# The gate travels inside the scattered rows, and the routing stretch is reordered, in a transformer layer with a mixture of experts

**Trace summary.** How to read it: one execution, slowest core, us unless ns; L and a number is a source line. 1 busy time by engine, 2 the same in 40 slices (tenths; PEclk the granted TensorE clock), 3 DMA queues, 4 the chain that set the end, 5 groups by cost and what they waited for, 6 DMA issues and landing times.

```text
span 1056.1 us, 16138 instructions
## 1 busy us (share of the span) xinstructions
PE 1028.1 (97%) x5570; PEld 720.2 (68%) x5570; DVE 726.8 (69%) x1206; ACT 551.9 (52%) x970; POOL 545.2 (52%) x309
## 2 busy tenths in 40 slices
PE   5999999999999999999999999999999999999996
PEld 5877556465564655545545568788899999998884
DVE  4549877878788788887888568723666666663164
ACT  3321565656666566665665663512455666663116
POOL 2200688988888988889888863173000000004500
PEclk9999999999999999999999999999999999999998
DMA  8945441444316253241353456372477777775604
GB/s 266 321 127 154 111 100 51 103 109 120 101 51 156 56 134 86 60 121 32 90 180 110 140 160 199 92 212 60 111 213 222 213 228 222 233 211 109 96 1 159
DMA packets 162181, 145.74 MB, mean 138 GB/s; under 512 B 42481, under 2 KB 125681, under 8 KB 161856
## 3 DMA queue, kind: packets, MB, share of 16 engines
q1 hardware_dynamic: 154720, 128.62, 43.8%
q0 software_dynamic: 6656, 15.93, 5.4%
q10 hardware_dynamic: 736, 0.30, 0.1%
HBM read 84.70 MB, written 35.67 MB: 114 GB/s over the span
## 4 chain that ended last, share of the span: by engine, by line
PE 89%; DVE 4%; DMA 2%; ACT 2%; issue 1%; SPq 0%; ACTq 0%; DVEq 0%
PE bank L829 20%; PE bank L987 13%; PE bank L1000 12%; PE bank L935 12%; PE bank L1137 10%; PE bank L923 8%; PE bank L1045 4%; PE bank L895 3%; PE bank L1012 3%; PE bank L836 2%; DVE mx L1648 1%; DMA raw<-in_L_ffn_W_dram 1%; PE bank L1114 1%; DMA lora_c<-in_L_attn_Ao_dram 1%; PE bank L868 1%
## 5 line engine op out<-in xcount | busy, mean ns | idle before, releaser
L1377 ACT ACTIVATE prob<-bank 128x512 f32<-128x512 f32 x512 | 290.1, 597 | 188.0 <-PE bank L987 180.0
L1648 DVE TENSOR_REDUCE mx<-bank 128x1 f32<-128x512 f32 x512 | 325.0, 679 | 75.4 <-PE bank L935 72.3
L758 POOL TENSOR_TENSOR psum<-psum,prob 128x1024 f32<-128x1024 f32 x156 | 366.8, 2392 | 0.0
L987 PE MATMUL bank<-Qs,Ks 97*128 97x512 f32 x512 | 208.7, 423 | 0.9 <-DMA Qs<-mrow 0.9
L935 PE MATMUL bank<-Ks,Qs 96*128 96x512 f32 x512 | 184.6, 405 | 2.9 <-DVE mx L1648 1.3
L987 PEld LDWEIGHTS bank<-Qs,Ks 97*128 97x128 f32 x512 | 94.2, 188 | 106.2 <-ACT prob L1377 74.3
L1000 PE MATMUL bank<-prob,V 128*32 128x512 f32 x1024 | 131.4, 602 | 0.0
L935 PEld LDWEIGHTS bank<-Ks,Qs 96*128 96x128 f32 x512 | 97.0, 189 | 49.3 <-DVE mx L1648 21.9
L808 POOL DMA_DIRECT2D oe_d<-oe_sb x16 | 8.7, 546 | 228.6 <-ACT oe_sb L1514 227.6
L758 POOL TENSOR_TENSOR psum<-prob,prob 128x1024 f32<-128x1024 f32 x32 | 76.1, 2399 | 62.7 <-ACT prob L1377 33.6
L923 PE MATMUL bank<-xThi,Wsl 128*128 128x512 f32 x256 | 98.4, 396 | 0.8 <-DVE plane_klo L1638 0.8
(11 more groups left out here) (257 smaller groups left out, 2075.7 us busy)
## 6 DMA issues: line engine op xcount, KB each, us to landing
raw<-in_L_ffn_W_dram SPq DMA_DIRECT2D x120, 256.0 KB, 3.6
Ks<-plane_khi SPq DMA_DIRECT2D x64, 128.0 KB, 2.5
Qs<-plane_qhi SPq DMA_DIRECT2D x64, 128.0 KB, 2.3
raw<-in_L_ffn_sw_dram SPq DMA_DIRECT2D x30, 256.0 KB, 4.0
xin<-in_L_attn_x_dram SPq DMA_DIRECT2D x16, 256.0 KB, 5.8
v_d<-v_sb POOLq DMA_DIRECT2D x16, 256.0 KB, 3.6
Ks<-plane_klo SPq DMA_DIRECT2D x32, 128.0 KB, 2.6
Qs<-plane_qlo SPq DMA_DIRECT2D x32, 128.0 KB, 2.3
```

What stands on the lines that cost most here:

```text
L758: po.tensor_tensor(psum[:, pr], (prob[0] if kc == 1 else psum)[:, pr], prob[kc % RING][:, pr], ALU.add).then_inc(sem("sum_done"), 1)
L987: nc.tensor.matmul(score_at(v, i), Ks[v.b][0:97, hh, kc * P:(kc + 1) * P], Qs[v.b][0:97, hh, v.hf * HALF:(v.hf + 1) * HALF], start=True, s ...
L1377: ACTV(prob[kc % RING][:, hh, :], score_at(v, i), ACT.Exp, scale=SCALE).then_inc(sem("exp_done"), 1)
L1648: ins = RED(mx[(hf + ahead) % 2][:, 4 * hh + qt, part:part + 1], src, AX.X, ALU.max)
```

**Timings so far.**

| | before |
|---|---|
| time, median of 3 runs | 1057.06 us (1056.27 to 1057.72) |
| the profiled execution's own time | 1057.72 us |
| its span in the profile | 1056.1 us |
| TensorE busy | 1028.1 us (97%) |
| VectorE busy | 726.8 us (69%) |
| ScalarE busy | 551.9 us (52%) |
| GpSimd busy | 545.2 us (52%) |
| TensorE in the 416 us from 640 us on | 403.8 us busy, of the 12.2 us idle 10.4 in the last 11 us |
| mean granted clock of TensorE | 0.996 |

**Reference program.**

```python
probs = jax.nn.softmax(xt @ Wg, axis=-1)
eidx = jnp.argmax(probs, axis=-1)
gate = jnp.take_along_axis(probs, eidx[:, None], 1)[:, 0]
oh = jax.nn.one_hot(eidx, E, dtype=jnp.int32)
pos = (jnp.cumsum(oh, axis=0) * oh).sum(-1) - 1
keep = pos < C
flat = jnp.where(keep, eidx * C + pos, E * C)
xd = jnp.zeros((E * C, d), x.dtype).at[flat].set(xt, mode='drop')
xd = xd.reshape(E, C, d)
h = jax.nn.silu(jnp.einsum('ecd,edh->ech', xd, W1)) * jnp.einsum('ecd,edh->ech', xd, W3)
oe = jnp.einsum('ech,ehd->ecd', h, W2).reshape(E * C, d)
out = jnp.take(oe, jnp.minimum(flat, E * C - 1), axis=0)
out = out * (gate * keep.astype(x.dtype))[:, None]
shared = jax.nn.silu(xt @ sw1) * (xt @ sw3) @ sw2
return (out + shared).reshape(b, sl, d)
```

**Change tried.** The scattered row grows from 512 to 514 floats, and the gate, the reciprocal of the softmax's sum, is written straight into the two floats behind each token's row; the row scatter carries it. The separate gate array, its 16 scatters, its zeroing and its load are gone. ScalarE copies the gate of each loaded slot tile into one of four columns of `gate_sb`, and the next slot load waits for ScalarE (`xd_hi`) and not for TensorE (`xd_t`). Beside this the order changes: `logits(1)` moves from behind `project(12)` to behind the loop, tile 15 is transposed into bank 4 in place of bank 7, a wait for evicted logits goes, and the three conversions `FIRST[0]` move on ScalarE and VectorE from before to behind the routing. Buffers of the early stage are laid out anew to make room. The whole diff:

```diff
@@ -45,6 +45,7 @@
 KC = L // P
 E = 8
 CAP = T // E
+ROW = D + 2
 F = 704
 FC = 6
 FTAIL = F - 5 * P
@@ -257,8 +258,7 @@
     wt_d = nc.dram_tensor("wt_d", [4, 2, P, DC, D], F32).ap()
     v_d = nc.dram_tensor("v_d", [T, D], F32).ap()
     attn_d = nc.dram_tensor("attn_d", [2, D, T], F32).ap()
-    xd_d = nc.dram_tensor("xd_d", [E * CAP, D], F32).ap()
-    gate_d = nc.dram_tensor("gate_d", [E * CAP, 1], F32).ap()
+    xd_d = nc.dram_tensor("xd_d", [E * CAP, ROW], F32).ap()
     oe_d = nc.dram_tensor("oe_d", [E * CAP, D], F32).ap()
     x_rows = x.rearrange("b l d -> (b l) d")
     out_rows = out.rearrange("b l d -> (b l) d")
@@ -315,21 +315,25 @@
 
 
     early = Arena(nc, region, small_at - V_BYTES)
-    rows_a = early("rows_a", [P, NT // 2, D], F32)
+    rows_a = early("rows_a", [P, NT // 2, ROW], F32)
     freed = early.at
-    at = [[early(f"at{i}{s}", [P, DC, P], FR) for s in ("hi", "lo")] for i in range(4)]
-    wo = [early(f"wo{s}", [P, DC, D], FR) for s in ("hi", "lo")]
-    xr = [early(f"xr{i}", [P, D], F32) for i in range(4)]
-    early_end = early.at
-    bo_bc = early("bo_bc", [P, D], F32)
+    at = [[early(f"at{i}hi", [P, DC, P], FR)] for i in range(4)]
+    for i in range(3):
+        at[i].append(early(f"at{i}lo", [P, DC, P], FR))
     wg_raw = early("wg_raw", [P, DC, E], F32)
     st6 = early("st6", [P, NT, 6], F32)
     mv = early("mv", [P, NT, 2], F32)
     ln_v, ln_s, ln_r, ln_t, ln_scale, ln_shift = (early(f"ln_{n}", [P, NT], F32) for n in ("v", "s", "r", "t", "scale", "shift"))
+    early.at = region + 2 * HG * L * 4
+    wo = [early(f"wo{s}", [P, DC, D], FR) for s in ("hi", "lo")]
+    xr = [early(f"xr{i}", [P, D], F32) for i in range(4)]
+    at[3].append(early("at3lo", [P, DC, P], FR))
+    early_end = early.at
+    bo_bc = early("bo_bc", [P, D], F32)
     mid = Arena(nc, small_at - V_BYTES, overlay)
     raw2 = [mid(f"raw2_{i}", [P, D], F32) for i in range(2)]
     r3 = {n: mid(f"r3_{n}", [P, NT, E], F32) for n in ("lg", "d", "ex", "c", "oh", "s0", "s1", "io")}
-    r2 = {n: mid(f"r2_{n}", [P, NT], F32) for n in ("mx", "sm", "gate", "em", "ps", "keep", "flat", "t")}
+    r2 = {n: mid(f"r2_{n}", [P, NT], F32) for n in ("mx", "sm", "em", "ps", "keep", "flat", "t")}
     tri = mid("tri", [P, P], BF16)
     allone = mid("allone", [P, P], BF16)
     oh_bf = mid("oh_bf", [P, NT, E], BF16)
@@ -337,14 +341,15 @@
     st2 = mid("st2", [P, NT, 6], F32)
     mv2 = mid("mv2", [P, NT, 2], F32)
     ln2_v, ln2_s, ln2_r, ln2_t, ln2_scale, ln2_shift = (mid(f"ln2_{n}", [P, NT], F32) for n in ("v", "s", "r", "t", "scale", "shift"))
-    gate_sb = mid("gate_sb", [P, E * CAP // P], F32)
-    wide = Arena(nc, overlay, sum_at)
-    rows_b = wide("rows_b", [P, NT // 2, D], F32)
+    gate_sb = mid("gate_sb", [P, 4], F32)
+    wide = Arena(nc, overlay, sum_at + 4 * NT // 2 * (ROW - D))
+    rows_b = wide("rows_b", [P, NT // 2, ROW], F32)
     w13 = [[wide(f"w13_{c}{s}", [P, 2, DC, P], FR) for s in ("hi", "lo")] for c in range(2)]
-    late = Arena(nc, sum_at, nc.sbuf_usable_end)
+    late = Arena(nc, wide.at, nc.sbuf_usable_end)
     raw13 = [late(f"raw13_{i}", [P, 2, DC, P], F32) for i in range(2)]
     w13 += [[late(f"w13_{c}{s}", [P, 2, DC, P], FR) for s in ("hi", "lo")] for c in (2, 3)]
-    xdi = [late(f"xdi{i}", [P, D], F32) for i in range(2)]
+    xdi_pair = late("xdi", [P, 2, ROW], F32)
+    xdi = [xdi_pair[:, i] for i in range(2)]
     late_at = late.at
     w13 += [[late(f"w13_{c}{s}", [P, 2 if c < FC - 1 else 1, DC, P], FR) for s in ("hi", "lo")] for c in (4, 5)]
     gate = Arena(nc, late_at, late.at)
@@ -355,7 +360,7 @@
     sa = [ffn(f"sa{i}", [P, 512], F32) for i in range(2)]
     hid = [[ffn(f"hid{i}{s}", [P, 512], FR) for s in ("hi", "lo")] for i in range(2)]
     oe_sb = [ffn(f"oe_sb{i}", [P, D], F32) for i in range(2)]
-    last_hid = xdi[0][:].bitcast(FR)
+    last_hid = xdi[0][:, 0:D].bitcast(FR)
 
     block = ctx.enter_context(nc.Block())
 
@@ -368,9 +373,13 @@
     def f32(ap):
         return ap.bitcast(F32)
 
+    def rows_gate(t):
+
+        return (rows_a if t < NT // 2 else rows_b)[:, t % (NT // 2)]
+
     def rows(t):
 
-        return (rows_a if t < NT // 2 else rows_b)[:, t % (NT // 2)]
+        return rows_gate(t)[:, 0:D]
 
     def a_bank(n):
 
@@ -389,7 +398,7 @@
 
     def x1_bank(t):
 
-        return bank[(2, 3, 5, 6, 7)[t % 5] if t < NT // 2 else (2, 5, 2, 5, 4, 5, 3, 7)[t - NT // 2]]
+        return bank[(2, 3, 5, 6, 7)[t % 5] if t < NT // 2 else (2, 5, 2, 5, 4, 5, 3, 4)[t - NT // 2]]
 
     def o_bank(t):
 
@@ -561,10 +570,15 @@
 
             if i == 0:
                 sp.wait_ge(sem("zeros"), 1)
-                sp.dma_start(gate_d.rearrange("(p n) o -> p (n o)", p=P), zeros[:, 0:E * CAP // P]).then_inc(sem("gate_zero"), 16)
-            n = E * CAP // P // len(ZERO_HALVES)
-            sp.dma_start(xd_d.rearrange("(p n) (a b) -> p (n a) b", p=P, a=8)[:, i * n * 8:(i + 1) * n * 8, :],
-                         zeros[:].unsqueeze(1).to_broadcast([P, n * 8, D // 8])).then_inc(sem("xd_zero"), 16)
+            width = D // 8
+            total = E * CAP // P * ROW // width
+            n = total // len(ZERO_HALVES)
+            flat = xd_d.rearrange("(p n) d -> p (n d)", p=P)
+            sp.dma_start(flat[:, i * n * width:(i + 1) * n * width].rearrange("p (a b) -> p a b", b=width),
+                         zeros[:].unsqueeze(1).to_broadcast([P, n, width])).then_inc(sem("xd_zero"), 16)
+            if i == 0:
+                rest = flat[:, n * len(ZERO_HALVES) * width:]
+                sp.dma_start(rest, zeros[:, 0:rest.shape[1]]).then_inc(sem("xd_zero"), 16)
 
         def load_wo():
 
@@ -662,8 +676,8 @@
                 r = value(e * CAP + j * P)
                 if not (isinstance(e, int) and e == 0):
                     turned = value(e * 2 + (j - 1))
-                    sp.wait_ge(sem("xd_t"), turned)
-                sp.dma_start(xdi[j][:], xd_d[bass.ds(r, P), :]).then_inc(sem(f"xd_ld{j}"), 16)
+                    sp.wait_ge(sem("xd_hi"), turned)
+                sp.dma_start(xdi[j], xd_d[bass.ds(r, P), :]).then_inc(sem(f"xd_ld{j}"), 16)
 
         def expert_weights(e):
 
@@ -674,9 +688,6 @@
             sp.wait_ge(sem(f"scat{i}"), 16 * 4)
         load_slots(0)
         load_set(W1[0], W3[0], W2[0], FC, in_set[3:])
-        sp.wait_ge(sem("gate_put"), 16 * NT)
-        sp.dma_start(gate_sb[:], gate_d.rearrange("(n p) o -> p (n o)", p=P),
-                     allow_slow_non_contiguous=True).then_inc(sem("gate_ld"), 16)
         load_slots(1)
         load_set(W1[0], W3[0], W2[0], FC, own)
         with sp.Fori(1, E - 1) as e:
@@ -788,18 +799,13 @@
         po.wait_ge(sem("y_done"), NT)
         po.memset(f32(w2[1][0:FTAIL, FC - 1]), 0.0).then_inc(sem("w2_zero"), 1)
         po.wait_ge(sem("w2_zero"), 1)
-        po.wait_ge(sem("xd_zero"), 16 * len(ZERO_HALVES))
+        po.wait_ge(sem("xd_zero"), 16 * (len(ZERO_HALVES) + 1))
         po.wait_ge(sem("routed"), 1)
         for t in range(NT):
             po.indirect_dma_start(out=xd_d, out_offset=bass.IndirectOffsetOnAxis(ap=sidx[:, t:t + 1], axis=0),
-                                  in_=rows(t), in_offset=None, bounds_check=E * CAP - 1,
+                                  in_=rows_gate(t), in_offset=None, bounds_check=E * CAP - 1,
                                   oob_is_err=False).then_inc(sem(f"scat{t // 4}"), 16)
 
-        po.wait_ge(sem("gate_zero"), 16)
-        for t in range(NT):
-            po.indirect_dma_start(out=gate_d, out_offset=bass.IndirectOffsetOnAxis(ap=sidx[:, t:t + 1], axis=0),
-                                  in_=r2["gate"][:, t:t + 1], in_offset=None, bounds_check=E * CAP - 1,
-                                  oob_is_err=False).then_inc(sem("gate_put"), 16)
 
 
         def store_oe(e):
@@ -1102,7 +1108,7 @@
                 if 5 <= t < NT // 2:
                     pe.wait_ge(sem("x1_lo"), t - 4)
                 elif t >= NT // 2:
-                    pe.wait_ge(sem("x1_lo"), (6, 8, 9, 10, 10, 12, 12, 12)[t - NT // 2])
+                    pe.wait_ge(sem("x1_lo"), (6, 8, 9, 10, 10, 12, 12, 13)[t - NT // 2])
                 turn(x1_bank(t), rows(t)).then_inc(sem("x1_t"), 1)
 
         def logits(i):
@@ -1164,13 +1170,11 @@
             if t == NT - 1:
                 pe.wait_ge(sem("x1_lo"), 7)
             project(t)
-            if t == 12:
-                logits(1)
             turn_x1(t - 4, t - 3)
+        logits(1)
         pe.wait_ge(sem("y_done"), NT - 2)
         up(0, 0, 0, 512, tokens(0))
         logits(2)
-        pe.wait_ge(sem("lg_ev"), 2)
         turn_x1(12, NT)
         pe.wait_ge(sem("conv13"), 2)
         up_half(1, 0, 512, tokens(0))
@@ -1461,7 +1465,7 @@
             for c in range(FC):
                 step(c, q, width)
                 if c == 0 and between is not None:
-                    take_oe(between)
+                    take_oe(*between)
                 if c == turned_after and slots is not None:
                     slots_hi(*slots)
```

(24 more changed lines are left out.)

**After the run.** Change in run time: +0.85%.

| | before | changed |
|---|---|---|
| time, median | 1056.96 us (1056.27 to 1057.72) | 1065.86 us (1063.95 to 1066.36) |
| ratio to before | | 1.0085, 95% interval 1.0068 to 1.0102 |
| the profiled execution: time, span, clock | 1057.72 us, 1056.1 us, 0.996 | 1064.92 us, 1063.3 us, 0.995 |
| GpSimd busy | 545.2 us | 530.0 us |

The change makes the kernel 8.9 us slower; 4.3 us slower was forecast. In a second comparison on one chip it was 1066.39 us against 1057.56 us, a ratio of 1.0082 (1.0068 to 1.0096).

What follows compares the result with a forecast made beforehand. TensorE was taken to bound the stretch from 640 to 1045 us. The terms 1.5 + 0.5 + 2.5 + 0.1 - 0.3 gave 4.3 us slower, 1061.3 us, range 1058.0 to 1063.3.

Steps and rivals of the forecast that it cites:

- TensorE as the bound: Between 640 and 1045 us, where the change acts, TensorE bounds the kernel and is idle for only about 2 us.
- nothing given back behind it: Behind the three waits no lost time is recovered, as TensorE is full there.
- The gate scatters, said to be off the path: Taking out the sixteen gate scatters and the gate's load removes work that nobody on the path waits for.
- The credit of 0.3 us: In front of the expert evictions, reading the scale at a fixed place saves 0.3 us.
- The wait for the scaled rows of tile 8: Where the second logits product stood, from 643.67 us, TensorE stands about 1.5 us until tile 8's scaled input is ready.
- The wait for bank 4: Tile 15's transposition, otherwise begun at about 664.3 us, waits 0.5 us for tile 12's bank, read until about 664.8.
- The wait for the weight conversions: The first down product waits for the second conversion, now behind the routing chain; the next starts near 685.1, 2.5 us later.
- The second reciprocal: The second reciprocal adds about 0.1 us.

**Why the prediction had the direction right and the size wrong.**

**Main cause.** The forecast was 4.3 us slower. The change is 8.9 us slower, mainly because of its new order, not because of the gate's new way. The order makes TensorE wait three times for VectorE in a stretch where it never had a pause of over 0.5 us, and behind the longest wait, 3.2 us, its granted clock is at 1.2 GHz for some microseconds. That low clock stands in one of the two traces of the changed kernel (mean clock 0.993) and not in the other (0.995). That it comes in most executions is an estimate from their mean clocks, 0.993 or 0.994 in 7 of 11.

The pieces, each from an experiment: the two waits of the moved logits product and of the bank of tile 15 cost 2.6 us with that part alone (1.0025, 1.0015 to 1.0035), 2.0 us of them seen as waits; the wait for the moved conversions costs 2.8 us when its pause is filled with other products (1.0026, 1.0016 to 1.0035); the low clock behind that pause costs 2.7 us, the gain from filling it with products that do nothing else in the changed kernel (1.0082 against 1.0056); the gate in the rows and the new buffers, with the old order, cost 1.5 us (1.0014, 1.0004 to 1.0023). Together 9.6 us where 8.9 us was measured, which agrees within the intervals.

**TensorE as the bound, and nothing given back behind it: right.** The delay in the profiled execution is 6.4 us at the up product behind the first two down products and still 6.2 us where the eight experts begin. The 0.2 us between is no waiting made good: 12 instructions of a down product take 2.72 to 2.74 us with the new buffer addresses where most took 2.77 us.

**The gate scatters, said to be off the path: right.** GpSimd is busy for 15 us less and nobody waited for it. With the gate in the rows and the old order the kernel was not faster but 1.5 us slower.

**The credit of 0.3 us, for ScalarE reading the gate at a fixed place as it evicts an expert's result: wrong.** TensorE's waits for the evicted expert results (`oe_sb`) sum to 0.9 us before and 0.9 us after. The added copies of ScalarE, 16 of 0.19 us, are off the path.

**The wait for the scaled rows of tile 8, which TensorE transposes once the second logits product has moved away, forecast 1.5 us: right in mechanism and about in size.** It is 1.2 us in the changed kernel's trace, 1.0 to 1.5 us in the other kernels with this order. The logits product had stood exactly in the time in which VectorE worked out the scaling. Moved away, it costs its 1.9 us in full at another place, and the hole stays.

**The wait for bank 4, into which tile 15 is now transposed, forecast 0.5 us: right in mechanism, 0.7 us in size.** ScalarE's read and VectorE's subtraction of tile 12 must both be done before tile 15 may be transposed there.

**The wait for the weight conversions that now stand behind VectorE's routing chain, forecast 2.5 us net: right as a wait.** TensorE waits for the low half of the second conversion (3.2 us where it waited 0.5 us before), and the two traces part by 2.6 us more across it (3.8 us ahead of it, 6.4 us behind it). VectorE could not use the freed time: it stood still for 3.95 us, since the routing chain starts when TensorE's transposes of the logits end, with or without the conversions ahead of it. The second reciprocal, forecast 0.1 us, lengthens that chain from 7.13 to 7.25 us.

**What failed: the step from the wait to its price.** The forecast sum had 4.5 us of waits, and the trace has 4.6 us more waits than before, so the waits were right. The prediction took each pause of TensorE at its own length and had no term for what stands behind it. With the conversions alone moved, the granted clock fell to 0.50 in the pause of 3.09 us and was back only near 687 us. The first 12 down products behind the pause started 0.43 us apart and not 0.23 us, and 24 of them took 8.36 us in place of 5.70 us. Twelve products that do nothing but fill the pause brought that kernel from a ratio of 1.0054 (1.0037 to 1.0071) to 1.0026 (1.0016 to 1.0035), with the wait for the conversions still there. The profiled execution of the changed kernel happened to keep its clock there, so its trace shows 7.2 us of loss and not 8.9 us; a second profile of the same kernel has the low clock, 8.48 us for the 24 products.

The Trainium skill, "TensorE: Matmul & The Clock Gate", section "HAM oscillation — how this bites in real kernels", tells of a kernel in which the wait for a DMA behind each burst of matmuls throttles TensorE again, so that the next burst starts cold. The two traces with the low clock agree (1.00 ahead of the pause, 0.50 to 0.59 behind it); the one profile that kept 1.00 behind a pause of 3.2 us shows that it need not happen each time.

**The second term that was missing: the rows and their addresses.** The prediction gave the wider rows in SBUF no price; with the gate in the rows and the old order the kernel was 1.5 us slower (1.0014, 1.0004 to 1.0023). Part of it is where the buffers lie. With the addresses alone changed, instructions of the expert up products of weight chunk 3 take 281 ns on average and not 279, those of chunk 4 277 ns, and the stretch of the eight experts, 195.0 us, is 0.6 us over the mean of the four traces with the old addresses (194.1 to 194.9); eight projections and what stands between them take 0.3 us more, and the last shared expert stretch 0.3 us less. The time of that kernel, 1.0009 (0.9996 to 1.0021), is too near to before to show a loss by itself. With the gate in the rows as well, the experts' stretch is 1.6 us longer than with the old addresses (mean of five traces, 1.0 to 2.0). What the other 1.0 us there comes from stays open, the gate's new way or spread between executions, and so does which property of the addresses counts; a better placing of the three conversions was not tried either.

**What to carry to other kernels.**

On an engine that is full, look at what stands in front of each wait before moving it: work that seems movable may be what hides another engine's latency, and it costs its full length elsewhere while the hole stays. Work ahead of a serial chain is free here because the chain starts on another engine's signal and the work is done before it comes; behind the chain it is on the path. In this kernel a pause of TensorE of some 3 us cost twice its length, 2.8 us for the wait and 2.7 us for the low clock; look at the granted clock behind each pause, and take more than one profile, as a single one may miss the second half.

**What was not expected of the hardware.**

- A pause of 3.1 to 3.2 us in a stream that was otherwise full brought the granted clock from 2.4 to 1.2 GHz in two of three profiles that had it unfilled, and it stayed there after the products had begun again. Pauses of 1.0 to 1.5 us and 0.7 us in the same stretch did not, in any of the five profiles that had them.
- The same matmul over 256 columns took 276 to 282 ns with shifted buffers where it took 279 to 280 ns before, by the addresses alone, at a granted clock of 1.00. With the addresses alone changed the eight experts took 0.6 us longer than the mean with the old ones, while 12 instructions of a down product over 512 columns took 2.72 us in place of 2.77 us.
